# Taking the unread TensorE products out of a two-layer graph kernel's head and tail

## The chip, the cores and the metric

The kernel runs on one core of a Trainium2 chip. The metric is the device time of one execution in microseconds. Three timed runs of the kernel before gave 438.79, 439.20 and 439.23 us, median 439.2.

## The reference

The input is 32 graphs of 256 nodes with 256 features, x (32, 256, 256), and an adjacency matrix of 256 by 256 for each. Only where adj is nonzero matters, beside its first row. Two layers run one after the other, each added to its input and normalised over the features.

```python
# layer 0: two hypergraph convolutions around a ReLU and a layer norm
H = (adj != 0); w = adj[:, 0, :]
Dn = 1 / (H @ w)            # 0 where the sum is not positive
Be = 1 / H.sum(axis=1)
conv(x, W, b) = Dn * (H @ (Be * (H.T @ (x @ W.T)))) + b
h = layer_norm(relu(conv(x, W1, b1)), gamma, beta)      # 512 features
x = layernorm(x + conv(h, W2, b2) + x)
# layer 1: graph convolution, A = max(H, eye), dinv = 1/sqrt(rowsum(A))
x = layernorm(x + tanh(dinv * (A @ (dinv * (x @ W))) + b))
```

## The kernel before

Each graph is worked through by five engines; the order of the instructions of each engine is written out by hand, as a list of waits and calls. Graphs 7 to 22 run in a loop unrolled four times, the ones before (the head) and after (the tail) are written out. The engines work on up to five graphs at a time.

All large products use two-part numbers: every operand is split into a high part (type fp32r, written by ScalarE as a cast) and a low part (the rest, by VectorE or GpSimd), and a product is the sum of high·high, high·low and low·high. For one graph TensorE does, in this order:

- the transposes of the signs Hb (graphs 0 to 2 only, `transpose_h0`, `h1`, `h2`; for the later graphs a DMA does it), which ScalarE (L954) makes from adj. ScalarE copies them out of PSUM (L965) and counts their rows, guards the count (L970), VectorE inverts it (L1772), ScalarE and GpSimd make the high and low part of H times that inverse (L974, L979, L408, L412);
- `s_product`: S = H Be H^T, 8 matmuls of 258 columns. ScalarE takes its high part (L991), VectorE its low part (L1785);
- `u_product`: U = x^T S, 12 matmuls of 256 columns. High part by ScalarE (L995), low part by VectorE (L1814);
- `r_product0` and `r_product1`: U W1, 6 matmuls of 512 columns each, biased into z by VectorE (L1833, L1841);
- transposes of z, then `w_product` with G (24 matmuls of 256 columns), `y_product` (12), `z_product` (8) and `a_product` (12), each some slots later.

In the head TensorE also transposes W1 (8 transposes, `transpose_w1`, needs the load `s_w1`), and G, which is W2 times gamma with its mean taken off (`transpose_g`, needs VectorE's L1809), and makes the product on the spread sum of beta times W2 (`bw_product`, L2854, needs VectorE's L1828).

In the tail, the products of the last graph are split by halves of 128 nodes (`last_w_product0` and so on), and everything behind them is short pieces on ScalarE, VectorE and GpSimd (last final store by L228 and L231).

Between real products stand `keep_busy(bank, n)` calls. They multiply the 128 by 128 bf16 identity with itself n times into a PSUM bank that is not in use; nobody reads the result. There are eight calls: of 29, 20, 31, 9 and 6 products in the head, of 10, 18 and 20 in the tail. They wait for nothing and signal nothing. TensorE takes its instructions in order, so a real product listed behind such a call starts after it.

Of the kernel before, what the change touches and what calls it, by code (L numbers as in the profile page):

```python
# [18 lines left out]
def bass_resnorm_graph_layers(nc, x, adj, W1, b1, gamma, beta, W2, b2, W, b, out):  # L19
    NG, C, D = x.shape  # L20
    DH = W1.shape[0]
    P = 128
# [19 lines left out]
    with ctx:  # L42
        def sb(name, shape, dt=F32):
            return ctx.enter_context(nc.sbuf_tensor(name, shape, dt))
# [5 lines left out]
        ident_bf = sb("ident_bf", [P, P], BF16)  # L50
# [66 lines left out]
        ps = ctx.enter_context(nc.psum_tensor("ps", [P, 8, 512], F32))  # L117
# [2664 lines left out]
        def _(pe):  # L2782
# [10 lines left out]

                return [(lhi, rhi), (lhi, rlo), (llo, rhi)]

            def keep_busy(bank, n):

                for _ in range(n):
                    nc.tensor.matmul(ps[:, bank, 0:P], ident_bf[:], ident_bf[:], start=True, stop=True)  # L2799

            def transpose_h0():
                for e in range(CT):
                    for c in range(CT):
                        last = nc.tensor.transpose(psHT[0][:, e * C + c * P:e * C + (c + 1) * P],
                                                   Hb[:, 0, c, e * P:(e + 1) * P], ident_bf[:])
                last.then_inc(p_ht0, 1)
# [7 lines left out]
            def s_product(g, j):  # L2814
                j2 = j % 2
                for c in range(CT):
                    cs = slice(c * P, (c + 1) * P)
                    last = product(ps[:, S_BANK[c], 0:C + 2],
                                   [(lambda q: HT[:, j, q, cs], lambda q: HBhi[:, j2, q]),
                                    (lambda q: HT[:, j, q, cs], lambda q: HBlo[:, j2, q])], CT)  # L2820
                last.then_inc(p_s, 1)
# [10 lines left out]
            def transpose_h1():  # L2832
                for e in range(CT):
                    for c in range(CT):
                        last = nc.tensor.transpose(psHT[1][:, e * C + c * P:e * C + (c + 1) * P],
                                                   Hb[:, 1, c, e * P:(e + 1) * P], ident_bf[:])
                last.then_inc(p_ht1, 1)
# [33 lines left out]
            def transpose_z0(g, j):  # L2871
                j2 = j % 2
                for h in range(2):
                    for c in range(CT):
                        last = nc.tensor.transpose(ps[:, V_BANK[0], h * C + c * P:h * C + (c + 1) * P],  # L2875
                                                   z[:, j2, c, (h + 0) * P:(h + 1) * P], ident[:])
                last.then_inc(p_v0, 1)
# [26 lines left out]
            def z_product(g, j):  # L2904
                j2 = j % 2
                for d in range(DT):
                    cs = slice(d * P, (d + 1) * P)
                    last = product(ps[:, Z_BANK, d * C:(d + 1) * C],
                                   [(lambda q: xdhi[:, j2, q, cs], lambda q: HT[:, j, q]),
                                    (lambda q: xdlo[:, j2, q, cs], lambda q: HT[:, j, q])], CT)  # L2910
                last.then_inc(p_z, 1)

            def a_product(g, j):
                j2 = j % 2
                for c in range(CT):
                    cs = slice(c * P, (c + 1) * P)
                    last = product(ps[:, A_BANK, c * D:(c + 1) * D],
                                   three(lambda q: zhi[:, j2, q, cs], lambda q: zlo[:, j2, q, cs],
                                         lambda q: Whi[:, q], lambda q: Wlo[:, q]), DT)
                last.then_inc(p_a, 1)  # L2920
# [21 lines left out]
            def last_z_product1():  # L2942
                product(ps[:, 1, 0:D], [(lambda q: xdhi[:, 1, q, 1 * P:2 * P], lambda q: HT[:, 3, q]),
                                    (lambda q: xdlo[:, 1, q, 1 * P:2 * P], lambda q: HT[:, 3, q])], CT).then_inc(p_z, 1)
# [30 lines left out]
                r_product1(t + 2, (k + 2) % 4)  # L2975

            pe.wait_ge(s_id, 7)
            keep_busy(3, 29)
            pe.wait_ge(a_h, 1)
            transpose_h0()  # L2980
            keep_busy(3, 20)
            pe.wait_ge(a_ht, 1)
            pe.wait_ge(s_w1, 16)
            transpose_w1()
            pe.wait_ge(a_hb, 1)
            pe.wait_ge(g_hb, 1)
            s_product(0, 0)
            keep_busy(1, 31)
            pe.wait_ge(v_s, 1)
            pe.wait_ge(g_x, 1)  # L2990
            u_product(0, 0)
            pe.wait_ge(a_h, 2)
            transpose_h1()
            keep_busy(0, 9)
            pe.wait_ge(g_c, 1)
            transpose_g()
            pe.wait_ge(v_u, 1)
# [10 lines left out]
            pe.wait_ge(v_z0, 1)  # L3008
            transpose_z1(0, 0)
            transpose_z0(0, 0)  # L3010
            keep_busy(6, 6)
            pe.wait_ge(v_u, 2)
            r_product1(1, 1)
            pe.wait_ge(v_v0, 1)
# [296 lines left out]
            last_w_product1()  # L3311
            pe.wait_ge(v_z, 30)
            a_product(29, 1)
            keep_busy(1, 10)
            pe.wait_ge(d_hwl_last, 2)
            last_y_product1()
            pe.wait_ge(a_x1, 31)
            last_y_product0()
            pe.wait_ge(g_xd, 31)
            z_product(30, 2)  # L3320
            keep_busy(1, 18)
            pe.wait_ge(v_z, 31)
            a_product(30, 2)
            pe.wait_ge(d_xdl_last, 2)
            last_z_product0()
            last_z_product1()
            keep_busy(0, 20)
            pe.wait_ge(v_z, 33)
            last_a_product0()
            last_a_product1()  # L3330
# [24 lines left out]
```

## Time and profile before

| | us |
|---|---|
| median of three runs | 439.2 |
| the profiled execution, its own time | 438.76 |
| its span, first to last instruction | 436.6 |
| TensorE busy in it | 424.4 |
| VectorE busy | 388.1 |
| GpSimd busy | 355.0 |
| ScalarE busy | 339.5 |

The span is that of the profiled execution; 2.2 us of its own time lie around it. Busy times are sums over the instructions of an engine; a busy TensorE is one that has a matmul in flight. Starts in the rows below are microseconds from the start of the span. In a timeline row the time behind the start is the length of the whole group, up to the end of its last instruction, so groups overlap a little where matmuls are pipelined; the distance from one matmul to the next is best read from the starts. What stands in square brackets is the time for which the engine had been idle before, and who ended it. The granted clock is given as a share of 2.4 GHz.

### The profile page before, as it was taken

The page shows a single profiled execution, that of the slowest core. Times are in us where ns is not written, and L with a number is a line of the kernel's source. Part 1 is how long each engine was busy: PE and PEld are TensorE (multiplying, and loading weights), DVE is VectorE, ACT ScalarE, POOL GpSimd, SP SyncE. Part 2 cuts the span into 40 slices and gives each one's busy share as a digit, 9 for nine tenths or more (in the row PEclk, how much of TensorE's full clock was granted, in tenths as well). Part 3 has the DMA queues.
Part 4 walks back from the last instruction along what each step waited for, and adds up shares of the span by engine and source line. Part 5 has one row for each costly group of instructions (what it writes and reads, how often), then busy time and mean ns, then how long its engine had stood idle before and what let it go on. Part 6 is the DMA issues. An engine that isn't in the chain of part 4 may idle for free.

```text
span 436.6 us, 9811 instructions
## 1 busy us (share of the span) xinstructions
PE 424.4 (97%) x3247; PEld 403.1 (92%) x3247; DVE 388.1 (89%) x1087; ACT 339.5 (78%) x838; POOL 355.0 (81%) x522
## 2 busy tenths in 40 slices
PE   7999999999999999999999999999999999999993
PEld 7788999999999999999999999999999999999983
DVE  1977888998999899999999999999999998999996
ACT  5685777889788788778778877877887887877754
POOL 3577867989888889888888988888898888796863
PEclk9999999999999999999999999999999999999998
DMA  7706021233112233321323222122332322110012
GB/s 230 192 15 158 14 62 48 63 86 86 49 51 78 81 87 85 84 49 47 78 78 84 84 84 52 45 78 78 84 84 62 86 60 63 48 38 16 33 49 73
DMA packets 62190, 31.92 MB, mean 73 GB/s; under 512 B 35792, under 2 KB 61520, under 8 KB 62160
## 3 DMA queue, kind: packets, MB, share of 16 engines
q1 hardware_dynamic: 62160, 31.54, 26.7%
q8 instruction: 16, 0.26, 0.2%
q14 instruction: 14, 0.11, 0.1%
HBM read 19.33 MB, written 8.39 MB: 63 GB/s over the span
## 4 chain that ended last, share of the span: by engine, by line
PE 87%; DVE 5%; ACT 3%; SPq 2%; POOL 1%; issue 1%; DMA 1%; POOLq 0%; DVEq 0%; ACTq 0%
PE ps L2788 80%; PE ps L2867 3%; PE ps L2875 3%; PE ps L2799 1%; DMA x_t<-in_x_dram 1%; SPq L221 1%; SPq L220 1%; DVE zlo L1908 0%; ACT HT L965 0%; DVE a_pre L1914 0%; DVE res L1828 0%; POOL res L459 0%; DVE HT L1845 0%; DVE ulo L1814 0%; ACT xhi L988 0%
## 5 line engine op out<-in xcount | busy, mean ns | idle before, releaser
L459 POOL TENSOR_TENSOR res<-x,a_pre 128x512 f32<-128x512 f32 x31 | 40.2, 1296 | 12.5 <-ACT a_pre L1049 12.5
L439 POOL TENSOR_TENSOR hwlo<-hw,hwhi 128x512 fp32r<-128x512 f32 x31 | 40.2, 1297 | 8.6 <-ACT hwhi L1026 8.6
L451 POOL TENSOR_TENSOR xdlo<-xd,xdhi 128x512 fp32r<-128x512 f32 x31 | 40.3, 1301 | 3.4 <-ACT xdhi L1030 3.4
L417 POOL TENSOR_TENSOR xlo<-x_t,xhi 128x512 fp32r<-128x512 f32 x32 | 41.4, 1293 | 1.1 <-ACT xhi L988 1.0
L431 POOL TENSOR_TENSOR xb<-x_t,b_b 128x512 f32<-128x512 f32 x32 | 41.8, 1306 | 0.2 <-DVE ps L1884 0.2
L2788 PE MATMUL ps<-Ghi,vlo 128*128 128x256 f32 x256 | 40.8, 282 | 0.0
L2788 PE MATMUL ps<-Glo,vhi 128*128 128x256 f32 x256 | 40.8, 282 | 0.0
L2788 PE MATMUL ps<-W1hi,uhi 128*128 128x512 f32 x128 | 40.5, 398 | 0.3 <-DVE ulo L1814 0.3
L2788 PE MATMUL ps<-Ghi,vhi 128*128 128x256 f32 x256 | 40.6, 281 | 0.0
L435 POOL TENSOR_TENSOR rs_v<-ag_v,half_pow 128x2 f32<-128x2 f32 x32 | 24.0, 750 | 20.1 <-DVE ag_v L1871 20.1
L2788 PE MATMUL ps<-W1lo,uhi 128*128 128x512 f32 x128 | 40.3, 396 | 0.0
L2788 PE MATMUL ps<-W1hi,ulo 128*128 128x512 f32 x128 | 40.2, 396 | 0.0
L2788 PEld LDWEIGHTS ps<-Ghi,vhi 128*128 128x128 f32 x256 | 34.8, 189 | 0.4 <-DVE vlo L1850 0.3
L2788 PEld LDWEIGHTS ps<-Glo,vhi 128*128 128x128 f32 x256 | 34.9, 188 | 0.0
L1058 ACT ACTIVATE out_t<-res,nb_o,rs_o 128x256 f32<-128x256 f32 x62 | 33.8, 598 | 1.3 <-POOL nb_o L467 1.3
L2788 PEld LDWEIGHTS ps<-Ghi,vlo 128*128 128x128 f32 x256 | 34.8, 188 | 0.0
L974 ACT CAST Behi<-icnt 128x2 fp32r<-128x2 f32 x32 | 6.1, 192 | 36.2 <-DVE icnt L1772 36.2
L412 POOL TENSOR_TENSOR HBlo<-HT,Belo 128x512 fp32r<-128x512 f32 x32 | 33.3, 1042 | 0.4
L1877 DVE SCALAR_TENSOR_TENSOR hw<-ps,rs_v,bW_b 128x256 f32<-128x256 f32 x62 | 27.1, 479 | 7.2 <-PE ps L2788 7.0
L1043 ACT ACTIVATE x<-ps,nb_y,rs_y 128x256 f32<-128x256 f32 x62 | 31.5, 557 | 0.3 <-POOL nb_y L455 0.3
L1902 DVE TENSOR_SCALAR xd<-ps,ag_y,rsd 128x256 f32<-128x256 f32 x62 | 30.7, 536 | 1.1 <-POOL rsd L447 1.0
L1862 DVE BATCH_NORM_STATS2 bn_v<-v 128x6 f32<-128x512 f32 x32 | 22.1, 690 | 10.0 <-ACT v L1019 9.9
(177 smaller groups left out, 1561.1 us busy)
## 6 DMA issues: line engine op xcount, KB each, us to landing
adj_t<-in_adj_dram SPq DMA_DIRECT2D x32, 256.0 KB, 2.9
x_t<-in_x_dram SPq DMA_DIRECT2D x32, 256.0 KB, 3.2
out_dram<-out_t SPq DMA_DIRECT2D x31, 256.0 KB, 3.0
wd_t<-in_adj_dram SPq DMA_DIRECT2D x64, 1.0 KB, 2.7
z<-in_L_gnn_W_dram SPq DMA_DIRECT2D x2, 512.0 KB, 4.5
HTb<-Hb SPq DMA_TRANSPOSE x58, 2.4
b_b<-in_L_gnn_b_dram SPq DMA_DIRECT2D x2, 256.0 KB, 6.5
x<-in_L_gnn_gamma_dram SPq DMA_DIRECT2D x1, 256.0 KB, 5.9
```

The costliest lines, as they stand in the source:

```text
L412: nc.gpsimd.tensor_tensor(HBlo[:, j2, :, 0:C], HT[:, j].bitcast(F32), Belo[:, j2].unsqueeze(2).to_broadcast([P, CT, C]), ALU.mult).then_in ...
L417: nc.gpsimd.tensor_tensor(xlo[:, j2], x_t[:, j], xhi[:, j2].bitcast(F32), ALU.subtract).then_inc(g_x, 1)
L431: nc.gpsimd.tensor_tensor(xb[:, j2], x_t[:, j], b2h_b[:], ALU.add).then_inc(g_xb, 1)
L435: nc.gpsimd.tensor_tensor(rs_v[:, j2], ag_v[:, j2, :, 1], half_pow[:], ALU.pow).then_inc(g_rsv, 1)
L439: nc.gpsimd.tensor_tensor(hwlo[:, j2], hw[:, j2], hwhi[:, j2].bitcast(F32), ALU.subtract).then_inc(g_w, 1)
L451: nc.gpsimd.tensor_tensor(xdlo[:, j2], xd[:, j2], xdhi[:, j2].bitcast(F32), ALU.subtract).then_inc(g_xd, 1)
L459: nc.gpsimd.tensor_tensor(res[:, j2], x1[:, j], th[:, j2], ALU.add).then_inc(g_res, 1)
L1043: last = nc.scalar.activation(x1[:, j, c], ps[:, Y_BANK, c * D:(c + 1) * D], ACT.Identity, bias=nb_y[:, j2, c:c + 1], scale=rs_y[:, j2, c: ...
L1058: last = nc.scalar.activation(out_t[:, j2, c], res[:, j2, c], ACT.Identity, bias=nb_o[:, j2, c:c + 1], scale=rs_o[:, j2, c:c + 1])
L1877: last = nc.vector.scalar_tensor_tensor(hw[:, j2, c], ps[:, W_BANK, c * D:(c + 1) * D], rs_v[:, j2, c:c + 1], bW_b[:], ALU.mult, ALU.add)
L1902: last = nc.vector.tensor_scalar(xd[:, j2, c], ps[:, Y_BANK, c * D:(c + 1) * D], ag_y[:, j2, c, 0:1], rsd[:, j2, c:c + 1], ALU.subtract, A ...
L2788: last = nc.tensor.matmul(out_ap, left(q), right(q), start=(n == 0), stop=(n == total - 1))
```

## The change

The helper and its eight calls are taken out. No wait, no real product and no other engine's instruction changes, and nothing changes in the loop.

```diff
-            def keep_busy(bank, n):
-
-                for _ in range(n):
-                    nc.tensor.matmul(ps[:, bank, 0:P], ident_bf[:], ident_bf[:], start=True, stop=True)
-
...
             pe.wait_ge(s_id, 7)
-            keep_busy(3, 29)
             pe.wait_ge(a_h, 1)
             transpose_h0()
-            keep_busy(3, 20)
             pe.wait_ge(a_ht, 1)
             pe.wait_ge(s_w1, 16)
             transpose_w1()
             pe.wait_ge(a_hb, 1)
             pe.wait_ge(g_hb, 1)
             s_product(0, 0)
-            keep_busy(1, 31)
             pe.wait_ge(v_s, 1)
             pe.wait_ge(g_x, 1)
             u_product(0, 0)
             pe.wait_ge(a_h, 2)
             transpose_h1()
-            keep_busy(0, 9)
             pe.wait_ge(g_c, 1)
             transpose_g()
...
             transpose_z1(0, 0)
             transpose_z0(0, 0)
-            keep_busy(6, 6)
             pe.wait_ge(v_u, 2)
             r_product1(1, 1)
...
             a_product(29, 1)
-            keep_busy(1, 10)
             pe.wait_ge(d_hwl_last, 2)
             last_y_product1()
             pe.wait_ge(a_x1, 31)
             last_y_product0()
             pe.wait_ge(g_xd, 31)
             z_product(30, 2)
-            keep_busy(1, 18)
             pe.wait_ge(v_z, 31)
             a_product(30, 2)
             pe.wait_ge(d_xdl_last, 2)
             last_z_product0()
             last_z_product1()
-            keep_busy(0, 20)
             pe.wait_ge(v_z, 33)
             last_a_product0()
             last_a_product1()
```

## Rows read from the trace of the kernel before

**Rows 1.** The page, busy us (share of the span) x instructions by engine.

```profile
PE 424.4 (97%) x3247; PEld 403.1 (92%) x3247; DVE 388.1 (89%) x1087; ACT 339.5 (78%) x838; POOL 355.0 (81%) x522
```

**Rows 2.** Timeline of TensorE, 0 to 45: start, us, line, tiles, count, idle before.

```profile
1.98 3.27 PE L2799 MATMUL ps<-ident_bf 128*128 128x128 bf16 x29 [1.98 <-POOL ident_bf L395]
5.04 0.63 PE L2804 MATMUL ps<-ident_bf,Hb 128*128 128x128 bf16 x4
5.47 1.61 PE L2799 MATMUL ps<-ident_bf 128*128 128x128 bf16 x20
6.91 1.04 PE L2811 MATMUL ps<-ident,z 128*128 128x128 f32 x8
8.91 0.48 PE L2788 MATMUL ps<-HBhi,HT 128*128 128x258 f32 x2 [0.95 <-POOL HBlo L412]
...
9.96 1.91 PE L2799 MATMUL ps<-ident_bf 128*128 128x128 bf16 x31
11.67 0.48 PE L2788 MATMUL ps<-Shi,xhi 128*128 128x256 f32 x2
...
13.19 0.40 PE L2835 MATMUL ps<-ident_bf,Hb 128*128 128x128 bf16 x4
...
14.49 1.09 PE L2843 MATMUL ps<-ident,a_pre 128*128 128x128 f32 x8 [0.40 <-DVE a_pre L1809]
15.34 0.71 PE L2788 MATMUL ps<-W1hi,uhi 128*128 128x512 f32 x2
...
17.33 0.71 PE L2854 MATMUL ps<-ident,res 128*128 128x128 f32 x4 [0.36 <-DVE res L1828]
...
23.59 0.73 PE L2788 MATMUL ps<-W1hi,uhi 128*128 128x512 f32 x2 [0.28 <-DVE ulo L1814]
...
43.97 0.51 PE L2788 MATMUL ps<-Whi,zhi 128*128 128x256 f32 x2 [0.56 <-DVE zlo L1908]
```

**Rows 3.** Chain that ended last, 0 to 45: start, us, engine, tile, line.

```profile
25.52 0.85 ACT HT L965 x4
...
29.00 0.53 ACT Hb L954
```

**Rows 4.** Timeline of ScalarE, 0 to 26.

```profile
3.59 0.63 ACT L954 ACTIVATE Hb<-adj_t 128x512 bf16<-128x512 f32 x1 [1.56 <-DMA adj_t<-in_adj_dram]
...
13.38 0.59 ACT L995 CAST uhi<-ps 128x512 fp32r<-128x512 f32 x1 [1.03 <-PE ps L2788]
```

**Rows 5.** Instructions on the tile z, 0 to 12: the W1 load and landings.

```profile
L200 SPq DMA_DIRECT2D z<-in_L_gnn_W_dram x1: 469/469/469, 2.3 to 2.3; - x1
...
DMA to landing us min/median/max: 4.0/4.5/5.0
```

**Rows 6.** Timeline of VectorE, 0 to 26.

```profile
10.91 0.68 DVE L1785 TENSOR_TENSOR Slo<-ps,Shi 128x512 fp32r<-128x512 f32 x1
...
15.07 0.17 DVE L1772 RECIPROCAL icnt<-cntg 128x2 f32<-128x2 f32 x1
...
15.94 1.34 DVE L1828 TENSOR_SCALAR res<-ones_sq,b_sum 128x128 f32<-128x128 f32 x2
```

**Rows 7.** Windows: stretch, length, busy (x) by engine, granted clock, DMA, GB/s.

```profile
431.00:433.00 2.00, 0.00 (x0) 0.00 (x0) 1.69 (x6) 1.46 (x4) 0.57 (x2) 0.95 0.36 131
433.00:436.60 3.60, 0.00 (x0) 0.00 (x0) 0.73 (x2) 0.00 (x0) 0.49 (x1) 0.50 0.41 146
```

**Rows 8.** Timeline of TensorE, 395 to 437.

```profile
419.62 0.50 PE L2788 MATMUL ps<-hwhi,Shi 128*128 128x256 f32 x2 [0.25 <-DVE hwlo L1942]
...
422.30 1.18 PE L2799 MATMUL ps<-ident_bf 128*128 128x128 bf16 x18
423.86 0.50 PE L2788 MATMUL ps<-Whi,zhi 128*128 128x256 f32 x2 [0.38 <-DVE zlo L1908]
...
426.84 1.29 PE L2799 MATMUL ps<-ident_bf 128*128 128x128 bf16 x20
428.42 0.50 PE L2788 MATMUL ps<-Whi,zhi 128*128 128x256 f32 x2 [0.29 <-DVE zlo L1982]
```

## The prediction

> **What bounds the kernel now.** I read the first lines of the page before anything else: TensorE is busy 424.4 of 436.6 us [rows 1]. A kernel whose TensorE has 12.2 us of idle time in all is set by TensorE, and whatever moves the start of its unbroken stretch moves the end. The removed instructions are 29+20+31+9+6 = 95 matmuls in the head and 10+18+20 = 48 in the tail. Next I read TensorE's timeline of the head and the tail to see where they lie, and whether a real product stands ready behind them.
>
> In the head [rows 2] TensorE begins with 29 fillers at 1.98, goes on to the transposes of graph 0's signs at 5.04, 20 fillers, the W1 transposes at 6.91, the first S product at 8.91, 31 fillers, the first U product at 11.67, 9 fillers, the G transposes at 14.49, the first R product, and then waits for the spread sum until 17.33. From there on it has small pauses only, 0.28 us at 23.59 and 0.56 us at 43.97. So the question in the head is when the product at 17.33 starts, and the ones behind it.
>
> The fillers also tell the clock. The first 29 take 5.04 - 1.98 = 3.06 us, 106 ns apart; the 31 at 9.96 take 1.71 us, 55 ns apart; the 20 at 5.47 take 1.44 us, a mean of 72 ns [rows 2]. 128 columns in 106 ns are 1.2 GHz, in 55 ns 2.4 GHz (less a little). With n of the 20 at 106 and the rest at 55, 106n + 55(20-n) = 1440 gives n near 7, so the clock rose near 5.47 + 7 x 0.106 = 6.2 us, after TensorE had been busy without a break since 1.98. At the end the granted clock is 0.95 over 431 to 433 and 0.50 after it [rows 7]: 0.95 is a tenth of those 2 us at half, so it fell near 432.8. The last twelve products began at 428.42 [rows 8] and at 0.12 us each were through near 430.0, 2.8 us earlier.
>
> **The change, part by part.** All sums are against the profiled execution: 438.76 us, of which the span is 436.6 and 2.2 lie around it. That is 0.4 us below the median of the three timed runs, 439.2.
>
> *29 fillers.* Graph 0's signs are written by ScalarE from 3.59 to 4.22 [rows 4], but TensorE's transposes start at 5.04, when the last filler is through. Here the fillers hold up real work, by 5.04 - 4.27 = 0.77 us (with 0.05 for the signal, an estimate). What follows is a chain without slack (transposes, ScalarE's copy and count, the inverse, GpSimd's low part of HB) that ends at the S product at 8.91. Without fillers it could start at 8.14. In between stand the eight W1 transposes. Of the two weight loads the quickest landed 4.0 us after its issue, the slowest 5.0 [rows 5]; W1 was issued at 2.27 and was in by 6.91, so it is the 4.0 one and lies there at 6.3. At full speed eight take 0.84 us (the 1.09 shown holds the drain of the last; the next product follows 0.85 us after the start of the same eight at 14.49) [rows 2]; at half speed about 1.63, until 7.95: just in front of 8.14. Had W1 landed only at 6.9, the S product would wait until 8.5. I take the first.
>
> *20 and 31 fillers.* They kept the clock up. Without them TensorE does about 0.5 us of work at 4.3, pauses until 6.3, works until the S product is done near 10, and pauses again until 11.67. I take this as too broken to raise the clock before the U product. The S product is 8 matmuls of 258 columns: now 1.05 us from 8.91 to 9.96. Half speed for it isn't in the trace; from the low-clock filler, scaled by columns, one is 0.215 us and eight are 1.72, +0.67; from the ratio of the two filler pitches, 1.93 x 1.05 = 2.03, +0.98. Together with the -0.77 that makes -0.10 to +0.21. I take 0: VectorE's low part of S starts at 10.91 as before [rows 6] and U can start at 11.67.
>
> *The U product* is 12 matmuls of 256 columns, 1.52 us from 11.67 to 13.19 [rows 2]. At 0.213 each it is 2.56, +1.04; by the ratio 2.93, +1.41. I take the first, as the row nearest in kind is the low-clock filler itself. The high part of U on ScalarE started at 13.38 [rows 4], right behind the product, and behind it in ScalarE's order stand graph 1's copy, count and guard; VectorE's inverse, the second beta product and the spread sum at 15.94 wait for these. The inverse at 15.07 starts within 0.14 us of VectorE's previous work, and after it the two follow at once [rows 6]; I give this chain no slack, so all 1.04 us reach the product at 17.33, which moves to 18.37.
>
> *9 fillers, and the work beside that chain.* The sign transposes of graph 1 take 0.23 us now and 0.43 at low clock; the G transposes then start at 14.66 instead of 14.49 and need 0.85 us, the first R product 1.48 (6 matmuls, 15.34 to 16.82) [rows 2]. At the high clock both are done by 17.0, at the low one by 14.66 + 1.64 + 2.56 = 18.86. TensorE is then busy without a break from 11.67, and I expect the rise somewhere in 14.5 to 18, as the first rise came 4.2 us after the start of unbroken work. Any rise before 17.9 leaves this work hidden under the wait until 18.37; if it comes later 0.5 us are added.
>
> *6 fillers* at 22.8 lie in a wait for VectorE and go at no gain: the product behind them waited 0.28 us more [rows 2].
>
> *Does the 1.04 us survive?* The only later pause that could absorb it is the 0.56 at 43.97 [rows 2]. It hangs on a load of x that SyncE issues behind a wait for graph 3's signs, which ScalarE makes at 29.00 in one unbroken run after the copy at 25.52 [rows 3], and this copy follows a TensorE transpose. So the pause moves along with TensorE. I take all 1.04; fully absorbed it would be 0.5.
>
> *The 48 fillers of the tail* stand ahead of waits: TensorE waited 0.25, 0.38 and 0.29 us after the last of them [rows 8], so nothing real starts earlier. TensorE's pauses become about 0.8 (10 x 0.055 + 0.25), 1.56 (422.30 to 423.86) and 1.58 us (426.84 to 428.42). I take it that the clock holds through them, since the fall at 432.8 came only after 2.8 us of full idleness: cost 0.
>
> Sum: -0.77 + 0.77 (S product and rounding) + 1.04 + 0 + 0 = about +1.0 us: 439.8 on the profiled execution's scale, 440.2 on the scale of the median.
>
> **What the notes say.** The trace showed the rise at 6.2 after unbroken work, and the fall after the last product. The Trainium skill, "TensorE: Matmul & The Clock Gate", section "What's actually happening", has it that "the default state is throttled, and activity releases the throttle"; by that rule the head without fillers runs slow until real work is dense, as I assume. The rows showed that the clock held through the 0.95 us pause at 8.91. The same page, section "HAM oscillation — how this bites in real kernels", tells of a kernel whose bursts of about 2 us, parted by waits of 3 to 5 us, fell back to the low clock each time; were pauses as short as those of this tail to do the same, the third rival below would hold. No row of before shows such pauses.
>
> **Rivals.**
>
> *Early rise (not slower).* The 3.8 us from 6.3 to 10.1 are nearly all busy at low clock (1.63 + 1.72 and small gaps) and might raise it before U starts. For it: unbroken work for 4.2 us did, and this is nearly as long. Against: it begins from a colder head. Then U costs nothing more, and the S product gains up to 0.77; the gain is all 0.77 only if the clock is up before 8.1, nothing if it is up after the product; I take 0.3. Time: 439.2 - 0.3 = 438.9, at best 438.4. It decides if the clock is up by 11.7.
>
> *Late rise.* The clock stays low past 18.4. Then +0.5 for the R product, +0.67 for S of graph 1, +1.16 for the R product of graph 0 behind it (6 x (0.427 - 0.234)). Up to 1.04 + 2.3 = 3.4: 442.5; half of it, 441.4, is the typical case.
>
> *The tail falls.* If the clock falls after the pause at 422.3 to 423.9 or the next one, the split Z products (8 x 0.095 = 0.76) and the last A products (12 x 0.095 = 1.14) run at half speed [rows 8], and nearly all of it is on the path to the last store: 1.1 to 1.9 us. With the forecast's head 441.3 to 442.1, with an early rise 440.0 to 440.8. It decides if pauses near 1.5 us between bursts of 1.5 us are too much.
>
> **How the numbers follow.** Forecast (+0.5 to +1.5, tail holds) 0.40; early rise 0.30; late rise 0.12; tail falls 0.18. About 0.2%, 0.88 us, is what a measurement of this kernel can tell from no change. The early rise is within it but for a quarter of its chance (0.07 faster, no more, since even its best case is 0.77 and needs a median taken low). Of the forecast a third lies below 0.88 because the clock may rise in the midst of U, so same is 0.23 + 0.14 + 0.01 (tail, with an early rise) = 0.38. Slower is 0.26 + 0.12 + 0.17 = 0.55. The forecast's own range is 439.6 to 440.8; the one for 8 in 10 takes in most of the early rise and of the falling tail: 438.6 to 442.2.
>
> **What would show it.** In the profile of after: sign transposes at about 4.3; S product at 8.1 to 8.3 with matmuls 0.21 us apart; U at 11.7 lasting 2.5 us; the product on the spread sum at 18.4; matmul pitches that halve between 14.5 and 18; steady state as before; tail products 0.12 us apart. I am wrong if U's matmuls are 0.12 apart (early rise), if the granted clock is low at 19 (late rise) or before 430 (tail), or if the pause at 43.97 swallows the shift.

## The result, and the profile after

Twenty-two timed runs gave a median of 440.12 us (438.71 to 441.84) for the kernel without its unread products, against 439.0 us (438.29 to 439.89) for the kernel before in as many runs. The ratio is 1.0023, with a 95% interval of [1.0015, 1.0032]: slower by about 1.0 us by that ratio and 1.1 us between the medians. Forecast was 440.2 and a small loss. The runs of the new kernel are spread wider: 4 lie at 438.7 to 439.0, 2 at 439.5, 12 at 440.0 to 440.5, 4 at 441.1 to 441.8. The profiled execution took 440.18 us and belongs to the large group; its span is 438.0, 1.4 us more than before.

TensorE's timeline of the new kernel, which answers to [rows 2]: start, us to the end of the group, line, tiles, count, idle before. The line numbers are lower by 5 behind the removed helper.

```profile
4.42 0.59 PE L2799 MATMUL ps<-ident_bf,Hb 128*128 128x128 bf16 x4 [4.42 <-ACT Hb L954]
6.61 1.94 PE L2806 MATMUL ps<-ident,z 128*128 128x128 f32 x8 [1.60 <-DMA z<-in_L_gnn_W_dram]
8.23 0.77 PE L2788 MATMUL ps<-HBhi,HT 128*128 128x258 f32 x2
...
11.96 0.77 PE L2788 MATMUL ps<-Shi,xhi 128*128 128x256 f32 x2 [1.67 <-DVE Slo L1785]
12.53 0.63 PE L2788 MATMUL ps<-Slo,xhi 128*128 128x256 f32 x2
...
14.66 0.65 PE L2830 MATMUL ps<-ident_bf,Hb 128*128 128x128 bf16 x4
15.11 1.49 PE L2838 MATMUL ps<-ident,a_pre 128*128 128x128 f32 x8
16.35 0.71 PE L2788 MATMUL ps<-W1hi,uhi 128*128 128x512 f32 x2
...
18.84 0.71 PE L2849 MATMUL ps<-ident,res 128*128 128x128 f32 x4 [0.85 <-DVE res L1828]
...
45.38 0.50 PE L2788 MATMUL ps<-Whi,zhi 128*128 128x256 f32 x2 [0.57 <-DVE zlo L1908]
```

The signs' transposes start 0.6 us earlier and the S product 0.7 us earlier. Then the low clock takes it back: the U product needs 14.66 - 11.96 = 2.70 us, 0.21 us a matmul (12.53 - 11.96 holds the first pair, later pairs start 0.43 us apart), where it needed 1.52. The eight G transposes take 1.24 us, between the 0.85 of full and the 1.7 of half speed: the clock rises inside them, at 16.0. (That time is the length of the clock's single high stretch, 419.8 us, counted back from its fall at 435.85.) By the product on the spread sum the new kernel is 18.84 - 17.33 = 1.51 us late, and at the a_product behind the pause near 44 us 1.41 us late. The pause itself is 0.57 us, as it was 0.56.

In the tail the pauses are there, but the clock holds in this execution. TensorE's timeline there, as in [rows 8]:

```profile
421.04 0.51 PE L2788 MATMUL ps<-hwhi,Shi 128*128 128x256 f32 x2 [0.82 <-DVE hwlo L1942]
...
425.28 0.50 PE L2788 MATMUL ps<-Whi,zhi 128*128 128x256 f32 x2 [1.40 <-DVE zlo L1908]
...
429.81 0.50 PE L2788 MATMUL ps<-Whi,zhi 128*128 128x256 f32 x2 [1.44 <-DVE zlo L1982]
```

The windows, as in [rows 7]; 0.96 over these 2 us puts the fall at 435.85:

```profile
434.00:436.00 2.00, 0.00 (x0) 0.00 (x0) 0.84 (x4) 0.32 (x1) 0.69 (x1) 0.96 0.35 126
```

**Where the shift is made.** VectorE's bias of z (L1833) comes once in each graph and serves as a milestone. Its starts, in us against the kernel before, worked out from VectorE's timelines of the profiled executions told of here:

```
graph            0      1      2      3      4     30     31
after         +1.51  +1.42  +1.43  +1.41  +1.41  +1.42  +1.42
head_out      +1.62  +1.28  +1.32  +1.32  +1.32  +1.32  +1.32
tail_out      +0.58  +0.13  +0.11  +0.27  +0.26  +0.30  +0.30
first49       -0.05  -0.01  +0.01  +0.91  +0.90  +0.92  +1.10
short_first   +0.13  -0.15  +0.20  +0.94  +0.94  +0.96  +0.97
only15        +0.40  +0.60  +0.62  +1.83  +1.83  +1.84  +3.23
thin31        +0.28  +0.21  +0.69  +1.51  +1.52  +1.56  +1.56
early_x       -0.02  -0.10  -0.11  -0.90  -0.89  -0.86  -0.87
early_x_out   +0.11  +0.04  +0.05  -0.78  -0.78  -0.78  -0.78
early_x_49    +0.62  +0.55  +0.54  -0.26  -0.26  -0.23  +0.48
cold_head     +1.45  +1.38  +1.38  +0.58  +0.57  +0.58  +0.58
warm_head     +0.30  +0.22  +0.25  -0.57  -0.58  -0.54  -0.02
```

Between graph 4 and graph 30 nothing moves by more than 0.04 us in any of them. TensorE passes on whatever stands at 53 us. In the full change all of it is made before 19 us.

### The profile page after: what moved, and what is told of

Read it like the earlier page. It is cut to its first block, busy times and chain, and to the rows that moved or that the text cites. A ratio compares the mean times of both kernels' runs of the same rounds, so it can differ in the third digit from the quotient of the medians.

```text
span 438.0 us, 9526 instructions
## 1 busy us (share of the span) xinstructions
PE 417.9 (95%) x3104; PEld 396.5 (91%) x3104; DVE 388.0 (89%) x1087; ACT 339.3 (77%) x838; POOL 354.3 (81%) x522
## 4 chain that ended last, share of the span: by engine, by line
PE 87%; DVE 4%; ACT 2%; DMA 2%; SPq 2%; issue 1%; POOL 1%; POOLq 0%; DVEq 0%
PE ps L2788 82%; PE ps L2862 3%; PE ps L2870 3%; DMA x_t<-in_x_dram 2%; DVE zlo L1908 0%; DVE a_pre L1914 0%; DVE z L1841 0%; SPq L193 0%; SPq L197 0%; POOL res L459 0%; SPq L221 0%; ACT xhi L988 0%; SPq L220 0%; ACT v L1019 0%; DVE HT L1845 0%
```

## The experiments

Each kernel was timed in five rounds against the kernel before on the same chip; medians, with the kernel before's of the same set in brackets and the 95% interval of the ratio:

| kernel | runs | us | ratio |
|---|---|---|---|
| head_out | 11 | 439.51 (438.86) | [1.0007, 1.0025] |
| tail_out | 11 | 438.97 (438.86) | [0.9995, 1.0013] |
| first49 | 5 | 440.76 (438.86) | [1.0030, 1.0057] |
| short_first | 11 | 439.38 (438.86) | [1.0003, 1.0021] |
| only15 | 6 | 441.43 (439.11) | [1.0041, 1.0066] |
| early_x | 7 | 438.12 (439.11) | [0.9969, 0.9991] |
| early_x_out | 11 | 439.32 (439.11) | [0.9990, 1.0018] |
| thin31 | 12 | 439.75 (438.85) | [1.0005, 1.0022] |
| short_pad | 11 | 438.77 (438.85) | [0.9985, 1.0002] |
| early_x_49 | 11 | 438.97 (438.85) | [0.9989, 1.0006] |
| cold_head | 11 | 439.26 (438.93) | [0.9986, 1.0010] |
| warm_head | 11 | 438.72 (438.93) | [0.9985, 1.0003] |

### Head or tail: head_out, tail_out

The one takes out the first five calls of the change's diff, the other the last three:

```diff
-            keep_busy(3, 29)
-            keep_busy(3, 20)
-            keep_busy(1, 31)
-            keep_busy(0, 9)
-            keep_busy(6, 6)
...
-            keep_busy(1, 10)
-            keep_busy(1, 18)
-            keep_busy(0, 20)
```

> Only the five filler calls of the head (95 products) are taken out; the tail keeps its 48. Theory (the loss lies in the head, chiefly the U product of graph 0 at the low clock): most runs near +1.0 to +1.4 us against the kernel before, a minority near 0, and none of those above +1.8 us. The product on the spread sum starts near 18.4 to 18.9 where the clock is low in the U product. Rival (the tail's pauses cost too, the clock falls there in some runs): the median is the same +1.0, but the slowest runs of the full change (above +1.8 us) are gone here and stand in the kernel without tail fillers instead.

> Only the three filler calls of the tail (48 products) are taken out. Theory: nothing real waited for them and the clock holds through pauses of 1.6 us: within 0.1 us of the kernel before in the median. Rival (the clock falls in one of the pauses in some runs): some runs are 1.1 to 1.9 us longer with a mean granted clock nearer 0.990 than 0.996, the rest are level.

The head alone costs 0.65 us between the medians and shows the trace of the full change: U from 11.78 to 14.51, +1.32 us from graph 2 on. None of its 11 runs is above 440.3. Only four of them lie at the +1.0 to +1.4 us that were expected of most; five are at 439.3 to 439.6. The tail alone costs 0.1 us, within its interval of no change, and its slowest run is 439.41. One of its runs has a mean clock of 0.990, but took 439.31, less than the rival asked for. So the head makes the loss. Of these three kernels, only the one with head and tail both out has runs above 441; I take it that they need a late rise and something else that happens in few runs. No profile shows such a run.

### Is the 31-product call needed: first49, thin31

first49 keeps the calls of 29 and 20 and drops the other six. thin31 changes one number of the kernel before:

```diff
-            keep_busy(1, 31)
+            keep_busy(1, 19)
```

> The first two calls of the head (29 and 20 products) stay, the other three of the head and all of the tail go. Theory: the clock is up near 6 us as before and the 1.7 us pause between the S and the U product doesn't let it fall, so U runs at 0.12 us a matmul and the head costs nothing: within 0.2 us of the kernel before, but for falls in the tail. Rival (the 31 products in front of U are needed to hold the clock): U runs at 0.21 us a matmul and the time is +1.0 to +1.4 us.

This missed, and in a way that neither theory had. The kernel lost 1.9 us in the median of five runs, more than the full change, although its first calls are the old ones: U starts at 11.62, at full speed, and graph 2 stands at +0.01. The 0.9 us appear between graph 2 and graph 3 (TensorE's pause near 44 us grew from 0.56 to 1.47), and another 1.0 at the end. The end first. TensorE's timeline of first49:

```profile
429.50 0.67 PE L2788 MATMUL ps<-Whi,zhi 128*128 128x256 f32 x2 [1.43 <-DVE zlo L1982]
429.96 0.63 PE L2788 MATMUL ps<-Wlo,zhi 128*128 128x256 f32 x2
...
431.67 0.63 PE L2788 MATMUL ps<-Whi,zlo 128*128 128x256 f32 x2
```

And its window over these products; the granted clock is the third value from the end:

```profile
429.50:432.30 2.80, 2.79 (x12) 2.50 (x12) 1.41 (x5) 1.73 (x4) 1.46 (x4) 0.53 0.00 0
```

The clock fell at 429.7, and the last twelve products run 0.21 us apart. Span less start of the first a_product is 392.7 us in before, after, head_out, tail_out and short_first, and 438.6 - 44.88 = 393.7 here, 1.0 us more. Of this 0.2 us lie between graphs 30 and 31 (+0.92 and +1.10 above), ahead of the fall; the fall costs 0.9 us. It is the third rival of the prediction, seen in this one profile. Of the full change no profile shows it. There the mean granted clock is 0.995 to 0.998 in twenty runs, and 0.990 and 0.991 in two of the four above 441 us; the other two, at 441.25 and 441.84, have 0.995 and 0.997, so a fall in the tail is not what made them slow. A low mean alone does not say where the clock was down: early_x_49's profile, further down, has 0.994 from a stretch in the head.

The other 0.9 us lie in SyncE's queue. Its timeline before (first fence) and in first49 (second):

```profile
33.29 1.17 SPq L220 DMA_TRANSPOSE HTb<-Hb  x1
34.51 1.25 SPq L221 DMA_TRANSPOSE HTb<-Hb  x1
...
37.96 0.98 SPq L206 DMA_DIRECT2D x_t<-in_x_dram  x2
```

```profile
33.28 1.17 SPq L220 DMA_TRANSPOSE HTb<-Hb  x1
34.50 2.16 SPq L221 DMA_TRANSPOSE HTb<-Hb  x1
...
38.87 0.98 SPq L206 DMA_DIRECT2D x_t<-in_x_dram  x2
```

One transpose by DMA took 2.16 us to issue in place of 1.25, and the load of x of graph 3 behind it came 0.9 us later. ScalarE waits for that load, and the a_product behind the pause near 44 us waits for ScalarE and VectorE behind it. In the packets of the profile a single one of 16 KB, of the instruction queue q8, lies at 34.66 us in first49. In the kernel before it lies at 26.75, in after at 43.82. The summary of DMA by queue for first49 over 34 to 36 us:

```profile
q1 hardware_dynamic: 716, 0.49, 75.9%
q8 instruction: 1, 0.02, 3.0%
```

The packet's place goes with the number of TensorE's instructions ahead of it, so I read it as TensorE's own instruction block: with 12, 46, 80 and 95 products fewer in the head, it lies at 30.30, 34.66, 38.61 and 43.82. That is a new theory, so thin31 tests it with one number changed.

> The kernel before with one number changed: the filler call in front of graph 0's U product has 19 products, not 31. Theory (TensorE fetches its instructions in blocks of 16 KB through a DMA queue; with fewer fillers the block that came at 26.8 us comes later, near 30.3 us as in short_first, and there it stands in the way of the two transposes by DMA at the head of the load chain): the head is as before up to 25 us, the second or third DMA transpose takes 2.0 us or more instead of 1.24, the pause of TensorE near 44 us grows from 0.56 to about 1.4, and the time rises by 0.6 to 0.9 us. Rival (the long transposes of first49 and short_first were chance): within 0.2 us of before.

SyncE's timeline of thin31:

```profile
29.76 1.27 SPq L220 DMA_TRANSPOSE HTb<-Hb  x1
31.09 2.12 SPq L221 DMA_TRANSPOSE HTb<-Hb  x1
33.26 1.09 SPq L190 DMA_DIRECT2D adj_t<-in_adj_dram  x2
```

The packet came at 31.20, the transpose beside it took 2.12 us, the median rose by 0.9. (The profiled execution stands at +1.5: some 0.2 of it are in its head, whose loads landed late.) This transpose is graph 3's, and ScalarE, which had not waited for it before, now does. Its timeline in thin31:

```profile
34.36 0.42 ACT L959 ACTIVATE HT<-HTb 128x256 fp32r<-128x256 bf16 x1 [0.93 <-DMA HTb<-Hb]
```

The pause near 44 grew to 0.95 only, since another of 0.50 opened at 41.46; I take both to wait behind this. U ran at full speed. The twelve runs fall into two halves, six at 438.91 to 439.53 and six at 439.96 to 440.55, and their ratio of 1.0014 is 0.6 us. Twelve unread products that lie in a wait, with no reader and the clock up in the profile, thus decide more than half a microsecond, and in about half of the runs a full one. That the packet meets the transpose in the slow half only is not shown; there is one profile.

### The first call, shortened: short_first, short_pad

The first two pairs are short_first; short_pad has the other three as well.

```diff
-            keep_busy(3, 29)
+            keep_busy(3, 20)
-            keep_busy(3, 20)
+            keep_busy(3, 17)
...
-            keep_busy(1, 31)
+            keep_busy(1, 37)
-            keep_busy(0, 9)
+            keep_busy(0, 14)
-            keep_busy(6, 6)
+            keep_busy(6, 7)
```

> All filler calls stay, but the first has 20 products instead of 29 and the second 17 instead of 20, so that the sign transposes of graph 0 find TensorE free when the signs are ready at 4.2. Theory (the 29 fillers delay real work by 0.77 us): the transposes start at 4.3 and the S product up to 0.77 us earlier, at 8.1 to 8.4; how much reaches the end is capped by the load of x, which landed between 8.5 and 9.8 us in the two profiles and stands ahead of the high part of S on ScalarE: -0.2 to -0.6 us. Rival (the chain is bound by the loads and by VectorE's low part of W1 anyway): the S product is earlier, but VectorE's low part of S is not, and the time is within 0.1 us of before.

> short_first with the 12 products it had fewer put back where TensorE waits anyway: calls of 20, 17, 37, 14 and 7 products. The count of TensorE's instructions up to graph 1 is that of before. Theory (short_first lost by the place of the fetch, not by its head): the fetch is back near 26.8 us, the transposes take 1.24 us, and the time is within 0.2 us of before, a little under it if the earlier S product counts for anything. Rival (short_first lost because the clock rose later): about +0.5 us as short_first.

The S product does start earlier, at 8.23, but VectorE's low part of S only at 10.83 against 10.91: it stands behind the low part of W1, whose high part came late because the clock rose at 7.9 and the W1 load had landed at 7.0. So the 0.77 us by which the 29 products hold up real work did not come back even where S ran at full speed. Instead 0.5 us were lost, which neither reading of the expectation had, because the packet lay at 30.30 and a transpose took 2.01 us. With the 12 products put back elsewhere, in short_pad, the packet lies at 27.27, the transposes take 1.27 and 1.24, and the time is level with before. (The profiled execution of short_pad is its slowest run, 0.8 us above the median. Its W1 load was in by 6.49 and U starts at 11.32, 0.35 earlier than before, but graph 0's milestone stands at +0.05: this gain did not reach the end either.)

### Is U at the low clock the loss: only15, cold_head, warm_head

only15 is the kernel after with one call kept, shortened:

```diff
             s_product(0, 0)
+            keep_busy(1, 15)
             pe.wait_ge(v_s, 1)
```

> All eight filler calls go but the third of the head, which keeps 15 of its 31 products, between the S and the U product of graph 0. Theory (the head's loss is the U product at the low clock, and unbroken work ahead of it would lift the clock in time): TensorE is busy from 6.5 on without a long break, the clock is up by 11.7 in most runs, U's matmuls are 0.12 us apart, and the time is within 0.3 us of before, but for falls in the tail. Rival (the loss is in the S product and the loads ahead of it, which these fillers come too late for): +1.0 us as without any.

SyncE's timeline of only15:

```profile
38.56 1.76 SPq L206 DMA_DIRECT2D x_t<-in_x_dram  x1
```

The head did what was meant: the clock rose at 10.1, U took 1.53 us, the product on the spread sum started at 17.68, 0.35 late and not 1.5. The time was still +2.3 us. The packet lay at 38.61, on the issue of the load of x (1.76 us in place of 0.49), and between graphs 2 and 3 the milestone goes up by 1.21 us; another at 393.68 came while the last two DMA transposes were in flight, which took up to 3.9 us to land instead of 2.4, and TensorE paused 1.14 us at 401.97 for graph 31's S product. The verdict on U therefore needed kernels without this: both with the load of x early (next part) and all tail fillers kept.

cold_head is early_x without the head's five calls; warm_head has three of them with other numbers:

```diff
-            keep_busy(3, 29)
-            keep_busy(3, 20)
...
-            keep_busy(1, 31)
+            keep_busy(1, 15)
-            keep_busy(0, 9)
+            keep_busy(0, 20)
-            keep_busy(6, 6)
+            keep_busy(6, 13)
```

> The load of x of graph 3 early, all tail fillers kept, no filler in the head. It is the base for warm_head. Theory (the clock rises too late for the U product in most runs): +0.9 to +1.3 us against early_x, that is -0.1 to +0.4 us against the kernel before; no run with a fall of the clock in the tail, so the spread is smaller than that of early_x_out.

> As cold_head, but with 15 unread products between graph 0's S and U product, 20 behind graph 1's sign transposes and 13 behind graph 0's z transposes; the first two calls stay out. The 15 leave TensorE busy from 6.5 us until just before U, and the 33 lie in waits and put the instruction fetch where first49 had it near the end of the run (390 us), off the transposes that only15's met. Theory (the head's loss is U at the low clock): the clock is up by 11.7 in most runs, U takes 1.5 us, and the time is 0.6 to 1.1 us below cold_head. Rival (the S product, the loads and VectorE's work decide): within 0.3 us of cold_head.

In warm_head 15 products bridge the pause before U:

```profile
10.09 1.82 PE L2799 MATMUL ps<-ident_bf 128*128 128x128 bf16 x15
11.82 0.64 PE L2788 MATMUL ps<-Shi,xhi 128*128 128x256 f32 x2
...
13.49 0.40 PE L2835 MATMUL ps<-ident_bf,Hb 128*128 128x128 bf16 x4
```

U takes 1.67 us there and 2.73 in cold_head (11.87 to 14.60), and the milestones differ by 1.15 us from graph 0 to graph 30, with S at the low clock in both. Two profiles without any filler in the head say the same: cold_head and early_x_out (next part) have one head, word for word, and start U at 11.87 and 11.76; where the clock was up U took 1.54 us, and graph 0 stands at +0.11 instead of +1.45. So U at the low clock is the bulk of the loss; the S product and what is ahead of it make 0.1 to 0.3 us (+0.11 in early_x_out, +0.30 in warm_head at graph 0). The medians differ by 0.54 us, less than the 0.6 expected: in warm_head 0.52 us go between graphs 30 and 31, where a packet at 388.44 lay on a DMA transpose that took 1.80 us. The runs of cold_head also show the other outcome: three lie at 437.97 to 438.19, where I take the clock to have risen early, eight at 439.1 to 440.0. The slowest of these, 440.02, has a mean clock of 0.991, with all tail fillers in place; no fall was expected there, and no profile shows where this one lay.

### The second gate: early_x, early_x_out, early_x_49

```diff
             load_adj(3, 3)
+            load_x(3, 3)
             sp.wait_ge(a_h, 1)
...
             wd_diagonal(5, 1)
-            load_x(3, 3)
             load_x(4, 0)
```

early_x has all fillers, early_x_out none, early_x_49 those of first49.

> The kernel before with all its fillers; only the load of x of graph 3 is issued earlier on SyncE, behind the load of adj of graph 3 (about 17 us) and not behind the transposes by DMA (38 us). In every profile so far the first a_product starts at a time T (43.97, 44.24, 44.88, 44.90, 45.29, 45.38) and the span is T + 392.7, + 1.0 where the clock fell in the tail; T hangs on the chain signs of graph 3 or 4, two DMA transposes, load of x of graph 3, its high part on ScalarE. Theory (this chain is a second gate behind the head): the 0.56 us pause there goes and the time falls by 0.4 to 0.6 us, and the spread of the runs shrinks. Rival (the work of graph 4 or VectorE is late next): less than 0.2 us.

> No fillers at all, and the load of x of graph 3 issued early as in early_x. Theory (the head's delay passes the gate at 44 us as a delay of TensorE's own stream): the difference to early_x is the same +1.0 to +1.4 us as between the two kernels before and after, so the time is about +0.6 us against the kernel before. Rival (the delay passed only because the load chain was late too, and TensorE has room to catch up without it): the difference to early_x is under 0.6 us.

> first49 (only the head's first two filler calls are left) with the load of x of graph 3 issued early. Theory (the fetch near 34.7 us costs through the load chain only, and this chain no longer sets the start of the first a_product): the +1.9 us of first49 against before shrinks to about -0.9 to -0.3, with single runs 1 us higher where the clock falls in the tail. Rival (the collision also holds up the transposes of graph 4, which the S product of graph 4 waits for): still +0.5 us or more against before.

The load has its own buffer and nothing to wait for. Moved up, the pause near 44 us is gone and graph 3 stands at -0.90, of which 0.56 are the pause; ScalarE's wait of 2.0 us for this load in the kernel before goes too, and I take the rest to be that. At 438.12 us this beats both kernels, by 1.0 us against before, more than the 0.4 to 0.6 expected. Without fillers it is 439.32, +1.2 against early_x, so the head's delay is not absorbed by removing the gate. Here a profiled execution caught the early rise: at 10.3, with U at 11.76 taking 1.54 us, and a span of 435.8, that of early_x within 0.1. Its three runs with a mean clock of 0.990 took 440.15 to 440.74, about 1 us more than those at 439.2 to 439.4, as a fall in the tail would make them. In early_x_49 the transpose again took 2.12 us, but nothing followed from it near 44. Still its median is 0.1 us above before, not 0.3 to 0.9 below it. The profile shows two losses against early_x. It stands at +0.62 already at graph 0; and between graphs 30 and 31 it loses 0.71 us more, where a packet at 388.68 lay beside a transpose that took 2.01 us, as in warm_head. The windows of early_x_49, with the granted clock as the third value from the end:

```profile
9.80:11.30 1.50, 0.04 (x1) 0.00 (x0) 1.19 (x5) 0.59 (x1) 1.00 (x1) 1.00 0.99 286
11.80:15.20 3.40, 3.40 (x20) 3.26 (x19) 2.93 (x11) 1.72 (x6) 1.01 (x2) 0.50 0.95 172
```

After a pause of 1.5 us behind the S product the clock fell to the lower level, at 11.8 us, when U had just begun at 11.37. In first49 the same pause left it up. So the 31 products do hold the clock, in some executions. Of early_x_49's eleven runs five have a mean clock of 0.991 to 0.994 (the profiled one, with this stretch in it, 0.994), of early_x's seven none; the expectation left this case out.

## Why the prediction was right, point by point

- *29 fillers, -0.77 us.* The transposes moved to 4.42 (0.62 earlier, the signs were ready at 4.28) and S to 8.23; forecast 8.14. Right as a move, and worth nothing: S at 0.215 us a matmul ate it, as summed.
- *S product, net 0.* Nearly. VectorE's low part of S began at 11.13 instead of 10.91 [rows 6]. ScalarE's high part of S stands behind its high part of x, and that load landed at 9.8 us, 6.5 us after its issue. In before it had landed by 9.1. The step named no load but W1's; this term was missed by 0.2 us.
- *U product, +1.04 us.* It took 2.70 us, not 2.56: +1.18. warm_head against cold_head prices it, with what hangs on it, at 1.15. It is most of the loss.
- *The chain to the spread sum, no slack.* Right. U's end moved by 1.47 and the product on the spread sum by 1.51.
- *G transposes and R product hidden, clock up between 14.5 and 18.* Right: up at 16.0, and TensorE waited 0.85 us for the spread sum.
- *The pause near 44 moves along.* Right in the size, 0.57 for 0.56, but its reason was too narrow. I took it for a wait on TensorE's earlier work. It is a chain of its own through SyncE's queue, and it was already the gate of the kernel before: without it 0.9 us go.
- *Tail, 0.* Right in the profile of the full change and for tail_out's median. First49's profile, with the same tail, has a fall that cost 0.9 us.

The sum was +1.0; the profiled spans differ by 1.4, the timed medians by 1.1. The sum was made for the profiles and undersized them by 0.4: S and what follows it was put at 0 and made 0.29 (U starts at 11.96 and not 11.67), U was put at 1.04 and took 1.18, and 0.1 was won back behind it. The medians differ by less because the profiled execution of the kernel before was a fast one, 0.24 us under its median, while that of the new kernel lies in the middle of its large group. So it is partly luck that 440.2 met 440.12: the 439.2 of three runs was 0.2 too high, and the sum 0.1 too low for the medians. Of the rivals, the early rise (438.9 forecast) has four runs at its time, 438.7 to 439.0, and a profile in early_x_out. The falling tail (441.3 to 442.1 forecast) has four runs near its time, but only two with the low mean clock that it needs, and those without a profile; what made the other two slow stays open. The late rise, past 18.4, wasn't seen in a profile. I had given the rivals as answers to which of four cases holds. At least the forecast's case and the early rise are the same kernel in different runs: the clock's rises come at other moments in each execution, and the kernel without fillers has lost its margin against that. The Trainium skill, "TensorE: Matmul & The Clock Gate", section "What you observe", has the time of the transition vary from run to run, by half a microsecond either way. The traces agree that it varies, but by far more in this broken work: 16.0, 17.7, 16.1 and 10.3 us in four heads without fillers.

The prediction's reading had one hole: unread instructions were counted only in engine time and clock. They also place TensorE's instruction blocks among the other packets. Here it cost nothing, by luck: with 95 fewer the packets lay at 23.7 and 43.8, one ahead of SyncE's chain from 31 to 40 and one behind it. The same Trainium skill, "Runtime: NRT & Kernel Launch", section "Instruction fetch mechanics", tells that instructions come in blocks of 16 KiB over a DMA queue and calls the cost of crossing a block boundary mostly hidden. The size agrees (0.26 MB in 16 packets before). The cost agrees for TensorE alone: between 45 and 398 us it has no pause above 0.12 us in any of the fourteen profiles, so it never waited for a block there. For the other engines it doesn't: a DMA transpose issued beside one took 0.6 to 0.9 us longer in first49, short_first, thin31, warm_head and early_x_49, and a load in only15 1.3 us. Why the issue is held up, by the queue or by the engine that moves the packet, stays open; no experiment separates the two.

Open too is how much of each kernel's median is the mix of executions. Eleven runs don't fix the share of early rises. head_out's +0.65 against the full change's +1.12 may be no more than that share; their intervals overlap.

## What to carry to other kernels

Work that keeps TensorE's clock up pays only where the next real product stands on the path to the end; here that product is U, which VectorE and ScalarE wait for, and 15 unread products in front of it (warm_head) were enough in the profile, while the tail's calls made 0.1 us in the median. Look where a profile's shift between two kernels first becomes constant: if that is a wait for a load, the queue that issues the load is the gate, and moving one load ahead of waits that it doesn't need (1.0 us here) is worth about as much as all of the fillers (1.1 us). And when the number of an engine's instructions changes, compare the places of the instruction queue's packets before an effect of 1 us is put down to the edit.

## What the hardware showed that I had not expected

- The fourteen profiles hold 812 DMA transposes, most of 1.2 us to issue. Twenty took 1.6 to 2.4 us, and every one of these had an instruction packet of 16 KB in flight beside it; no other took more than 1.50. Twenty-three more had such a packet beside them and were not long.
- Most of the long ones cost nothing. The kernel before has one of 1.91 us at 129.28, the kernel after one of 2.01 us at 143.06, and no milestone moves there. A late issue counts only where the work behind it is already waited for, as over 29 to 40 us and 388 to 394 us.
- A pause of 1.5 us in TensorE came before a fall of the granted clock in one execution of this head (early_x_49, to 0.50 at 11.8 us) and not in another (first49); in the tail pauses of 1.40 and 1.43 us came before a fall at 429.7 in first49 and none in tail_out.
- The landing of the first load of x, issued at 3.33 us in both, came at 9.8 us in the kernel after and by 9.1 in the kernel before.
